# Column tiles for the variance and the first attention's projections; part of the state-space layers' work moved to GpSimd and ScalarE

**Profile.** How to read it: one execution, slowest core, us unless ns; L and a number is a source line. 1 busy time by engine, 2 the same in 40 slices (tenths; PEclk the granted TensorE clock), 3 DMA queues, 4 the chain that set the end, 5 groups by cost and what they waited for, 6 DMA issues and landing times. The chain is left out here.

```text
span 2644.1 us, 29543 instructions
## 1 busy us (share of the span) xinstructions
PE 2278.3 (86%) x9592; PEld 991.5 (38%) x9632; DVE 1703.9 (64%) x2422; ACT 1208.4 (46%) x2392; POOL 686.6 (26%) x638
## 2 busy tenths in 40 slices
PE   8999999957569979887999779987889988978878
PEld 3333334412112224354555334433334436533333
DVE  5666665558877735543463664579995446569995
ACT  3555563148647853221342234356644422246652
POOL 1111110042211110021101010058871013048872
PEclk9999999969879989997967889999889999989989
DMA  3000000032000001000000000022210000022220
GB/s 156 1 1 1 1 1 0 0 48 41 9 2 1 1 30 67 1 1 1 0 1 1 0 0 0 0 89 90 84 60 1 0 1 2 1 65 92 92 74 16
DMA packets 23990, 68.32 MB, mean 26 GB/s; under 512 B 2784, under 2 KB 8992, under 8 KB 22944
## 3 DMA queue, kind: packets, MB, share of 16 engines
q1 hardware_dynamic: 22976, 65.66, 8.1%
q10 hardware_dynamic: 864, 0.79, 0.2%
HBM read 58.50 MB, written 1.57 MB: 23 GB/s over the span
## 5 line engine op out<-in xcount | busy, mean ns | idle before, releaser
L3791 POOL TENSOR_TENSOR l_drive<-l_du,l_bsb 128x1024 f32<-128x1024 f32 x126 | 299.7, 2400 | 50.4 <-DVE l_du L3688 28.2
L3373 PE MATMUL l_py<-l_state,w_const 128*128 128x512 f32 x512 | 271.3, 658 | 32.5 <-DVE l_state L3551 30.3
L3543 DVE TENSOR_TENSOR_SCAN l_state<-l_decay,l_drive 128x1024 f32<-128x1024 f32 x128 | 290.7, 2280 | 9.7 <-ACT l_decay L3484 7.7
L287 POOL TENSOR_TENSOR l_nx_small<-l_nx_small,w_const 128x4 f32<-128x4 f32 x50 | 53.7, 1075 | 870.4 <-DVE l_nx_small L281 870.4
L426 ACT ACTIVATE l_probs<-l_psp,l_stats 128x512 f32<-128x512 f32 x256 | 173.1, 683 | 150.4 <-DVE l_stats L436 150.4
L3484 ACT ACTIVATE l_decay<-l_delta,l_a 128x511 f32<-128x511 f32 x256 | 165.3, 681 | 143.5 <-DVE l_state L3543 143.3
L1301 DVE TENSOR_REDUCE l_tops<-l_ring 128x2 f32<-128x1024 f32 x128 | 151.5, 1221 | 46.0 <-PE l_ring L1292 45.6
L434 DVE TENSOR_REDUCE l_stats<-l_psp 128x2 f32<-128x1024 f32 x128 | 156.2, 1221 | 35.7 <-PE l_psp L388 35.0
L742 DVE SCALAR_TENSOR_TENSOR l_product<-l_psu,w_gated,l_first 128x512 f32<-128x512 f32 x104 | 78.1, 751 | 134.4 <-ACT l_first L716 134.0
L3373 PEld LDWEIGHTS l_py<-l_state,w_const 128*128 128x128 f32 x512 | 106.0, 211 | 154.0 <-issue 98.1
L1373 ACT ACTIVATE l_shared<-l_ring 128x512 f32<-128x512 f32 x256 | 138.9, 598 | 47.6 <-PE l_ring L1363 47.4
(11 more groups left out here) (609 smaller groups left out, 4325.9 us busy)
## 6 DMA issues: line engine op xcount, KB each, us to landing
l_bsb<-l_rows SPq DMA_DIRECT2D x64, 512.0 KB, 3.7
l_csb<-l_rows SPq DMA_DIRECT2D x32, 256.0 KB, 3.3
l_stack<-l_parts SPq DMA_DIRECT2D x84, 64.0 KB
w_gated<-in_gated SPq DMA_DIRECT2D x1, 3297.5 KB, 12.0
w_mha<-in_mha SPq DMA_DIRECT2D x1, 2568.5 KB, 13.4
w_ssm<-in_ssm SPq DMA_DIRECT2D x2, 1171.0 KB, 16.0
w_moe<-in_moe SPq DMA_DIRECT2D x1, 2248.0 KB, 18.3
w_const<-in_const SPq DMA_DIRECT2D x1, 1325.0 KB, 7.7
```

What stands on the lines that cost most here:

```text
L3373: mm = pe.matmul(py[:, t, :], eye, state[:, k % STATES, t, :], start=False, stop=k % NS == NS - 1, skip_group_check=True)
L3543: dve.tensor_tensor_scan(state[:, k % STATES, :, :].rearrange("p t s -> p (t s)"), decay[:, k % 2, :, :].rearrange("p t s -> p (t s)"), dr ...
L3791: pool.tensor_tensor(drive[:, k % RING, :, :], du[:, :, :], bsb[:, k // 2 % RING, k % 2, :].unsqueeze(1).to_broadcast([P, CT, S]), ALU.mult)\
```

**Old kernel.**

| what | value |
|---|---|
| time, median of 3 runs | 2659.15 us (2653.92 to 2665.01) |
| profiled execution | 2645.94 us, span 2644.1 us |
| TensorE matmuls busy | 2278.3 us, 86% of the span |
| TensorE weight loads busy | 991.5 us, 38% |
| VectorE busy | 1703.9 us, 64% |
| ScalarE busy | 1208.4 us, 46% |
| GpSimd busy | 686.6 us, 26% |
| mean granted TensorE clock | 0.919 of full speed |

**Task.**

```python
def _layernorm(x, axis=-1, eps=1e-05):
    m = jnp.mean(x, axis=axis, keepdims=True)
    v = jnp.var(x, axis=axis, keepdims=True)
    return (x - m) / jnp.sqrt(v + eps)

# layer 0: 16 heads of 64, softmax over the queries
q = jnp.einsum('bsd,hpd->bhsp', x, q_w) + q_b      # k and v alike
scores = jnp.einsum('bhqp,bhkp->bhqk', q, k) / jnp.sqrt(jnp.float32(P))
attn = jax.nn.softmax(scores, axis=2)
ctx = jnp.einsum('bhqk,bhkp->bqhp', attn, v)
out = ctx.reshape(ctx.shape[0], ctx.shape[1], H * P) @ l_w.T + l_b

# layers 10 and 14: 256 inner channels d, 16 states n
h = silu(causal_conv(x @ in_proj)[..., :256]); A = -jnp.exp(A_log)
dlt, Bm, Cm = split(h @ x_proj_w, [64, 80])
delta = softplus(dlt @ dt_proj_w + dt_proj_b)
def step(state, t):
    state = dA_t * state + dBu_t                   # exp(delta A), (delta h) B
    return state, jnp.einsum('bdn,bn->bd', state, c_t)
y = (ys + h * D_param) * silu(res)
return y @ out_proj_w

# the whole: x = x + layer_i(_layernorm(x)), i = 0 ... 15
```

**Patch.** Four things. (1) The variance matmul swaps its operands: instead of the squares as weights and one column of 1/128 as data, the weights are a 128x32 block of 1/128 and the squares are the data, four token tiles into four column tiles of 32; each token's variance then stands in 32 partitions, and VectorE picks its own by a product with a 0/1 matrix and a reduction. The diagonal is built in that order of tokens. All layers' norms do so, the first one (normalise) too. (2) In the first attention the query, key, value and output projections, one matmul with 128 output rows, become two with 64 each. (3) In the state-space layers GpSimd makes the two subtractions of the split of batches 1 to 3, after the drives of steps 12 and 14; VectorE made them after the scans of steps 10 and 12. The matrix that spreads C is built in pieces, without the rows that GpSimd reads itself. (4) In these layers ScalarE makes the diagonals of the inner norms with four activations of 128x128 each.

```diff
@@ -110,12 +111,23 @@
+def own_tokens(core):
+
+    return core.w("const", "own_token").rearrange("p (t j c) -> p t j c", t=TT, j=TT)
+
+
+def by_token(rstd):
+
+    return rstd.unsqueeze(1).unsqueeze(3).to_broadcast([P, TT, TT, QUAD])
+
+
 def normalise(nc, core, name):
...
@@ -270,20 +288,26 @@
         for t in range(TT):
-            mm = pe.matmul(self.bank(b)[:, t:t + 1], self.square_of(n)[:, t * P:(t + 1) * P],
-                           self.L.core.w("const", "mean", 0, 1), start=True, stop=True, skip_group_check=True)
+            mm = pe.matmul(self.bank(b)[t * QUAD:(t + 1) * QUAD, 0:P], self.L.core.w("const", "mean"),
+                           self.square_of(n)[:, t * P:(t + 1) * P], start=True, stop=True, skip_group_check=True,
+                           tile_position=(0, t * QUAD))
         mm.then_inc(self.var_in.sem, 1)
...
         dve.wait_ge(self.powered.sem, self.powered.at(0, self.reused(n)))
-        dve.tensor_scalar(self.small_of(n)[:, 0, :], self.bank(b)[:, 0:TT], LN_EPS, None, ALU.add).then_inc(self.eps_in.sem, 1)
+        own = self.own[:, n % self.sets, :]
+        dve.scalar_tensor_tensor(own, self.bank(b)[:, 0:P], LN_EPS, self.L.core.w("const", "own"), ALU.add, ALU.mult)\
+            .then_inc(self.own_in.sem, 1)
+        dve.wait_ge(self.own_in.sem, self.own_in.at(0, n + 1))
+        dve.tensor_reduce(self.small_of(n)[:, 0, :], own.rearrange("p (j c) -> p j c", j=TT), AX.X, ALU.add)\
+            .then_inc(self.eps_in.sem, 1)
...
         pool.wait_ge(self.eps_in.sem, self.eps_in.at(0, n + 1))
-        pool.wait_ge(self.diag_in.sem, self.diag_in.at(0, self.reused(n)))
+        pool.wait_ge(self.diag_in.sem, self.diag_in.at(0, self.pieces * self.reused(n)))
         pool.tensor_tensor(self.small_of(n)[:, 1, :], self.small_of(n)[:, 0, :], self.L.core.w("const", "minus_half", 0, TT), ALU.pow)\
...
@@ -291,13 +315,22 @@
         dve.wait_ge(self.spread_in.sem, self.spread_in.at(0, self.reused(n)))
-        dve.tensor_tensor(self.diag_of(n)[:, :, :], self.L.core.w("const", "eye").unsqueeze(1).to_broadcast([P, TT, P]),
-                          self.small_of(n)[:, 1, :].unsqueeze(2).to_broadcast([P, TT, P]), ALU.mult)\
-            .then_inc(self.diag_in.sem, 1)
+        dve.tensor_tensor(self.diag_of(n)[:, :, :].rearrange("p t (j c) -> p t j c", j=TT), own_tokens(self.L.core),
+                          by_token(self.small_of(n)[:, 1, :]), ALU.mult).then_inc(self.diag_in.sem, 1)
+
+    def diag_by_scalar(self, act, b):
+
+        n = b - self.first
+        act.wait_ge(self.powered.sem, self.powered.at(0, n + 1))
+        act.wait_ge(self.spread_in.sem, self.spread_in.at(0, self.reused(n)))
+        to, own = self.diag_of(n)[:, :, :].rearrange("p t (j c) -> p t j c", j=TT), own_tokens(self.L.core)
+        for j in range(TT):
+            act.activation(to[:, :, j, :], own[:, :, j, :], ACT.Copy, scale=self.small_of(n)[:, 1, j:j + 1])\
+                .then_inc(self.diag_in.sem, 1)
...
         n = b - self.first
-        pe.wait_ge(self.diag_in.sem, self.diag_in.at(0, n + 1))
+        pe.wait_ge(self.diag_in.sem, self.diag_in.at(0, self.pieces * (n + 1)))
         pe.wait_ge(self.eps_in.sem, self.eps_in.at(0, n + 1))
...
@@ -356,8 +389,10 @@
             for i in range(2):
-                pe.matmul(misc[:, i, :], w(("wq", "wk")[i], h * P, (h + 1) * P), xn(b), start=True, stop=True)\
-                    .then_inc(L["qk_ps"].sem, 1)
+                for c in range(2):
+                    mm = pe.matmul(misc[c * HD:(c + 1) * HD, i, :],
+                                   w(("wq", "wk")[i], h * P + c * HD, h * P + (c + 1) * HD), xn(b), start=True, stop=True)
+                mm.then_inc(L["qk_ps"].sem, 1)
...
@@ -367,13 +402,16 @@
                     pe.wait_ge(L["v_sb"].sem, L["v_sb"].at(0, n - 1))
-                to = misc[:, n % 2, :]
+                to = n % 2
             else:
...
                 pe.wait_ge(L["v_sb"].sem, L["v_sb"].at(0, 2 * TT * b + n))
-                to = misc[:, 0, :]
-            pe.matmul(to, xn(b, t * P, (t + 1) * P), w("wv", half * S, (half + 1) * S), start=True, stop=True)\
-                .then_inc(L["v_ps"].sem, 1)
+                to = 0
+            for c in range(2):
+                lo = t * P + c * HD
+                mm = pe.matmul(misc[c * HD:(c + 1) * HD, to, :], xn(b, lo, lo + HD), w("wv", half * S, (half + 1) * S),
+                               start=True, stop=True)
+            mm.then_inc(L["v_ps"].sem, 1)
...
@@ -406,8 +444,10 @@
             pe.wait_ge(L["done"].sem, L["done"].at(0, g))
-            pe.matmul(misc[:, 1, :], w("wl", h * P, (h + 1) * P), heads_out[:, g % 2, :], start=True, stop=True)\
-                .then_inc(L["joined"].sem, 1)
+            for c in range(2):
+                mm = pe.matmul(misc[c * HD:(c + 1) * HD, 1, :], w("wl", h * P + c * HD, h * P + (c + 1) * HD),
+                               heads_out[:, g % 2, :], start=True, stop=True)
+            mm.then_inc(L["joined"].sem, 1)
...
@@ -3351,7 +3393,7 @@
             pe.wait_ge(L["read"].sem, L["read"].at(0, own_reads(k)))
-            pe.matmul(pc[:, :], spread16[:, n, :], parts[:, b % 2, :], start=True, stop=True)\
+            pe.matmul(pc[:, :], spread16[:, own_reads(n), :], parts[:, b % 2, :], start=True, stop=True)\
                 .then_inc(L["rows_c"].sem, 1)
...
@@ -3511,18 +3553,18 @@
-        def rest_part(dve, b):
-            dve.wait_ge(L["split"].sem, L["split"].at(b, 1))
-            dve.tensor_tensor(rest[:, :], low[0:R, :], parts[0:R, b % 2, :], ALU.subtract).then_inc(L["split"].sem, 1)
+        def rest_part(pool, b):
+            pool.wait_ge(L["split"].sem, L["split"].at(b, 1))
+            pool.tensor_tensor(rest[:, :], low[0:R, :], parts[0:R, b % 2, :], ALU.subtract).then_inc(L["split"].sem, 1)
...
-        def last_part(dve, b):
-            dve.wait_ge(L["split"].sem, L["split"].at(b, 4))
-            dve.tensor_tensor(parts[2 * R:3 * R, b % 2, :], rest[:, :], mid[:, :], ALU.subtract)\
+        def last_part(pool, b):
+            pool.wait_ge(L["split"].sem, L["split"].at(b, 4))
+            pool.tensor_tensor(parts[2 * R:3 * R, b % 2, :], rest[:, :], mid[:, :], ALU.subtract)\
                 .then_inc(L["split"].sem, 1)
...
@@ -3580,7 +3622,7 @@
                     project_delta(pe, 0, t)
-                pe.wait_ge(L["consts"].sem, L["consts"].at(0, 1))
+                pe.wait_ge(L["consts"].sem, L["consts"].at(1, 0))
                 spread_c(pe, 0)
...
@@ -3648,8 +3690,12 @@
                         nx.keep_by_scalar(act, (n - 4) // 5)
+                    if not ahead and n in (8, 13):
+                        nx.diag_by_scalar(act, (n - 8) // 5)
+                nx.diag_by_scalar(act, 2)
                 if inner == B:
                     nx.square(act, B - 1)
+                    nx.diag_by_scalar(act, B - 1)
...
@@ -3698,10 +3744,6 @@
                     if b + 1 < B:
-                        if n == 10:
-                            rest_part(dve, b + 1)
-                        if n == 12:
-                            last_part(dve, b + 1)
                         if n == 13:
...
@@ -3710,29 +3752,23 @@
                             nx.eps(dve, 0)
-                        if n == 6:
-                            nx.diag(dve, 0)
                         if n == 7:
...
                             nx.eps(dve, 1)
-                        if n == 12:
-                            nx.diag(dve, 1)
                         if n == 13:
...
                 read_out(dve, PAIRS - 1)
-                nx.diag(dve, 2)
                 nx.scale(dve, 2)
...
                     nx.eps(dve, B - 1)
-                    nx.diag(dve, B - 1)
                     nx.scale(dve, B - 1)
...
@@ -3760,8 +3796,14 @@
                     late.rstd(pool, B - 1)
-                pool.tensor_copy(spread16[:, :, :], core.w("const", "spread")[:, NS:].unsqueeze(2)
-                                 .to_broadcast([3 * R, NS, P])).then_inc(L["consts"].sem, 1)
+                spread = core.w("const", "spread")
+                pool.tensor_copy(spread16[:, 0, :], spread[:, NS:NS + 1].to_broadcast([3 * R, P])).then_inc(L["consts"].sem, 1)
+                for i in range(PER):
+                    lo = NS + i * BY_POOL + POOL_AT + 1
+                    rows = min(BY_POOL - 1, 2 * NS - lo)
+                    pool.tensor_copy(spread16[:, i * (BY_POOL - 1) + 1:i * (BY_POOL - 1) + 1 + rows, :],
+                                     spread[:, lo:lo + rows].unsqueeze(2).to_broadcast([3 * R, rows, P]))\
+                        .then_inc(L["consts"].sem, 1)
...
@@ -3793,6 +3835,14 @@
                         read_by_pool(k - 2)
+                    if b + 1 < B and n == REST_AT:
+                        pool.wait_ge(L["drive"].sem, L["drive"].at(0, k))
+                        rest_part(pool, b + 1)
+                        pool.wait_ge(L["split"].sem, L["split"].at(b + 1, 2))
+                    if b + 1 < B and n == LAST_AT:
```

(45 more changed lines are left out.)

**Forecast.** It took TensorE to bound the first attention and VectorE the two state-space layers. Gains of 14 + 5 + 1 + 6 + 4 = 30 us gave 2630 us, between 2602 and 2656.

**Effect.** New time over old: 0.9852, so faster.

The changed kernel takes 2617.69 us (median of 4, 2614.89 to 2620.14) against 2656.53 us (2649.46 to 2665.01) for the kernel before in the same comparison: a ratio of 0.9852 with a 95% interval of 0.9819 to 0.9885, 38.8 us or 1.5% faster. Its profiled execution has a span of 2613.6 us, 30.5 us less than before: the profiled execution of before, 2645.94 us, was shorter than each of the four that give the 2656.53 us.

A forecast was written before the change was run, and what follows sets the result against it.

The forecast's parts named there:

- the two limits: TensorE was said to be full in the first attention, and VectorE in the two state-space layers.
- Subtractions to GpSimd: State-space layers: over 23 us leaves VectorE; 60% counted because two of ScalarE's busiest steps lie there: 14 us gained.
- Diagonals to ScalarE: State-space layers: three inner diagonals a layer, 1.40 us each, leave VectorE, less a longer variance read: about 5 us gained.
- the smaller spread matrix: A smaller first copy of the spread matrix was counted as 1 us gained.
- Variance in column tiles: About 64 norms: TensorE's 0.9 us per variance falls to 0.3 to 0.4 us; 6 us gained in all.
- The offset that I expected: Over about 64 norms, TensorE is relieved of 32 us and VectorE loaded with 22 us.
- Attention in halves: First attention: streams stay as long; only seams between 64-column context and full-width projections shrink: 4 us gained.
- seam: First attention: switch between 64-column context and full-width projections, put at 0.1 us or so in each of 64 slots.
- The way to the other side: Halves not overlapping, 20 us more variance work on VectorE, state-space gain lost to GpSimd: 2685 us; slower given 0.08.

**Why the prediction was right, and where its reasons were not.**

The prediction was 2630 us with a range of 2602 to 2656 us, from a sum of 30 us; the change brought 38.8 us. The main cause: VectorE sets the pace of the two state-space layers, and the change takes 9.3 us of busy time off it in each; the layers became 10.1 and 8.1 us shorter (273.1 to 263.0 us, 271.8 to 263.7 us). The next is TensorE in the first attention, 382.9 to 375.0 us, then the cheaper variance in the layers that matmuls fill. The time and the two limits were foreseen; several terms of the sum came near for other reasons than those given. By the ratios of the four parts, each tried alone, the terms came to 14, 6, 12 and 7 us for the 14, 6, 6 and 4 us counted: the 9 us that the sum lacked are in the variance and in the attention.

**Subtractions to GpSimd, counted at 14 us: 14.3 us by the ratio, 13.6 us by the two layers. The size was right by luck, the reason wrong.** I took 23 us off VectorE and kept 60% because ScalarE is busy at those steps. That is not where the rest went: with the subtractions alone moved, VectorE waited 3.9 us for ScalarE's decays in layer 10, as before. Its six subtractions of 11.8 us a layer went, but its eight additions of the softplus, with two SBUF inputs each and untouched by the change, rose from 9.2 to 15.2 us, since GpSimd now works without a pause there and each of the six made beside it waits for the GpSimd instruction under way, where before only the first of each pair did. VectorE was relieved of 6.3 us a layer, and the layer became 6.8 us shorter. With a subtraction of the same shape, its result unused, back on VectorE where each real one had been, half of the gain was lost (269.8 and 268.7 us for 266.3 and 265.0). I had read that waiting off the subtractions' 2 us before (0.68 us where GpSimd is idle), and did not ask which instruction would wait next.

The granted clock rose as well, from 0.90 to 0.94 in layer 10 with the subtractions alone moved, and is not the cause: VectorE's waits for TensorE there were 17.8 us before and 17.6 us after.

**Diagonals to ScalarE and the smaller spread matrix, counted at 5 + 1 us: the diagonals alone made the two layers 2.1 and 2.0 us shorter, and the kernel 0.22% (0.09 to 0.35%), 2 to 9 us.** I had put the mean of four diagonals, 1.40 us, on each of the three that move; the one that stays takes 2.35 us, and the three took 3.2 us together. VectorE's busy time fell by 2.9 us a layer. The sum was loose as well: 6 x 1.4 us less 6 x 0.35 us is 6.3 us, not 5. The spread matrix was not tried alone, so no run shows its 1 us; what it certainly does is make room: the new constants take 2176 bytes a partition, and with the whole spread matrix the state-space layers' tiles don't fit beside them.

**Variance in column tiles, counted at 6 us: 6.6 us by the profiled spans, 0.45% (0.33 to 0.57%), 9 to 15 us, by the ratio.** TensorE's share of a variance fell from 0.87 to 0.36 us, as estimated at 0.3 to 0.4. VectorE pays 0.58 us for 0.16, a little over my 0.35 us more. The offset that I expected is there, but by layer: those full of matmuls gain 0.7 to 3.4 us, and layers 4 and 8 lose 2.6 and 3.1 us (layer 6 too, 1.3 us, but that is less than its time varies with unchanged code, 140.1 to 146.2 us). Whether they lose by the pick or by the lower granted clock beside it (0.85 to 0.83 in layer 4, 0.79 to 0.76 in layer 8) the runs don't settle.

**Attention in halves, counted at 4 us: 6.0 us in the layer, 7 us by the ratio of the halves alone (0.9973).** The mechanism was right, the size of a seam was not. I had put 0.1 us on each of 64 slots, which would be 6.4 us, and counted 4. It is 0.15 to 0.2 us in the 32 slots where the value or output projection follows the context, and 0.05 us where query and key follow, because there TensorE mostly waits for VectorE. The full-width matmuls of the norms inside the layer took 1.6 us of it back. One kind of projection in halves alone gave 1.1 us (query and key), 0.3 us (value) and, for the output projection, 3.3 us the other way.

**The way to the other side, halves that don't overlap and a state-space gain lost to GpSimd, did not come about.** 256 half-width query and key matmuls took 61.6 us for the 62.8 us of 128 wide ones. GpSimd took the subtractions at 1.15 us each and still waits 19.7 us before its drives.

Joining each pair of the additions that now wait for GpSimd brought the kernel to 2607.75 us (ratio 0.9834, interval 0.9807 to 0.9861), the lowest time of all versions, though not clear of the changed kernel's interval.

**What to carry to other kernels.**

When work goes from VectorE to GpSimd, count what it frees as the fall in VectorE's whole busy time: a busier GpSimd holds up VectorE's other instructions with two SBUF inputs, so make those few and large (one of 128x1024 took 2.4 us where two of 128x512 took 4.6). Where matmuls of different tile widths alternate, bring neighbouring groups to one width, and all of them: one group alone can add a seam instead of removing one. Length less the limiting engine's busy time, over several versions, is a quick check on whether that engine is the limit: here it stayed within 3 us over five versions, and where it grew, to 35.0 us with the joined additions, the engine's waits had grown. And before a layer's 1 to 3 us are read as an effect, see how much it varies with unchanged code; here it was 0.1 us in one layer and 9 us in another.

**What the runs showed of the hardware.**

- A change from 64-column tiles to full-width matmuls cost TensorE about 0.2 us, half of it seen in the distance to the group (1.87 us for 1.77) and half in the distance after it (0.96 us for 0.86).
- An addition of 128x512 on VectorE from two SBUF inputs took 0.68 us beside an idle GpSimd and up to 2.83 us beside a busy one; a subtraction of 32x512 took 0.68 us and 2.02 us. As one instruction of 128x1024 the addition took 2.4 us for the 4.6 us of two.
- GpSimd's power took 1.07 us for 128x4 and 20.8 us for 128x128, while its product of 128x128 took 0.4 us.
- The granted clock of the first state-space layer was 0.90 before and 0.96 after, with 497 and 498 matmuls in 273.1 and 263.0 us. Over the versions it was mostly higher where the layer was shorter; the runs do not show which of the two follows the other.
